# The calls of four compute engines in another order, and four groups of idle products fewer

**Profile.** The page is one execution under the profiler, slowest core; times in us unless marked ns, Lnnn a source line. Parts: engine busy times, 40 slices in busy tenths (PEclk is TensorE's granted clock), DMA queues, the critical chain, the costliest instruction groups (busy, mean ns, idle before and its releaser), DMA issues. The chain is left out here.

```text
span 196.3 us, 3772 instructions; the slowest of 8 cores (195.5 to 196.3 us)
## 1 busy us (share of the span) xinstructions
PE 186.7 (95%) x1279; PEld 169.4 (86%) x1279; DVE 142.1 (72%) x379; ACT 135.1 (69%) x284; POOL 107.7 (55%) x152
## 2 busy tenths in 40 slices
PE   4999989999999999999999999998978999999994
PEld 4989878788998898989989989898968998899794
DVE  2489898989687293596698576379565997798752
ACT  3527959779998984689999959863598346723410
POOL 4312089664255657683445976556866447945600
PEclk9999999999999999999999999999999999999999
DMA  4999100098000000003003002104200000000033
GB/s 119 268 243 350 44 0 0 3 252 199 9 2 0 0 5 0 0 2 110 0 0 110 0 0 56 56 0 121 95 3 0 0 0 0 3 0 3 4 105 107
DMA packets 8802, 11.13 MB, mean 57 GB/s; under 512 B 968, under 2 KB 6736, under 8 KB 8656
## 3 DMA queue, kind: packets, MB, share of 16 engines
q1 hardware_dynamic: 8784, 10.90, 19.3%
HBM read 9.85 MB, written 1.05 MB: 56 GB/s over the span
## 5 line engine op out<-in xcount | busy, mean ns | idle before, releaser
L1296 DVE TENSOR_TENSOR pT_lo<-banks,pT_hi 128x512 fp32r<-128x512 f32 x40 | 26.5, 682 | 10.0 <-ACT pT_hi L820 10.0
L892 ACT ACTIVATE p<-p,nm 128x512 f32<-128x512 f32 x40 | 28.5, 722 | 0.1
L1254 DVE CUSTOM_DVE_ANT_0 q<-mask,banks,some 128x512 f32<-128x512 bf16 x36 | 25.1, 742 | 4.5 <-issue 2.1
L1689 POOL TENSOR_TENSOR h_lo<-yb,h_hi 128x512 fp32r<-128x512 f32 x14 | 18.0, 1294 | 14.4 <-ACT h_hi L820 14.4
L820 ACT ACTIVATE pT_hi<-banks 128x512 fp32r<-128x512 f32 x40 | 22.6, 596 | 4.1 <-PE banks L554 3.6
L1684 POOL TENSOR_SCALAR yb<-yb 128x512 f32<-128x512 f32 x20 | 12.5, 630 | 23.3 <-ACT yb L917 23.3
L554 PE MATMUL banks<-ident,p 128*128 128x128 f32 x144 | 19.3, 275 | 0.4 <-DVE pT_lo L1296 0.4
L917 ACT ACTIVATE yb<-banks 128x512 f32<-128x512 f32 x20 | 11.4, 593 | 11.4 <-PE banks L415 11.4
L871 ACT ACTIVATE p<-q,f1col 128x512 f32<-128x512 f32 x28 | 18.6, 721 | 0.1
L413 PE MATMUL banks<-Wo_hi,h_hi 128*128 128x256 f32 x64 | 18.4, 287 | 0.0
L554 PEld LDWEIGHTS banks<-ident,p 128*128 128x128 f32 x144 | 16.1, 140 | 2.2 <-DVE pT_lo L1296 1.3
(11 more groups left out here) (218 smaller groups left out, 607.0 us busy)
## 6 DMA issues: line engine op xcount, KB each, us to landing
p<-adj SPq DMA_DIRECT2D x2, 512.0 KB, 7.4
xb<-x SPq DMA_DIRECT2D x2, 512.0 KB, 10.1
p<-L_gnn_W_out SPq DMA_DIRECT2D x1, 1024.0 KB, 12.7
turned_heads<-W_heads_turned SPq DMA_DIRECT2D x1, 768.0 KB, 11.7
xa<-x SPq DMA_DIRECT2D x2, 256.0 KB, 3.7
y<-L_gnn_W_heads SPq DMA_DIRECT2D x2, 256.0 KB, 6.8
yb<-L_gnn_W_heads SPq DMA_DIRECT2D x2, 256.0 KB, 11.4
xa<-adj_turned SPq DMA_DIRECT2D x1, 512.0 KB, 5.0
```

The costliest lines, as they stand in the source:

```text
L892: nc.scalar.activation(p[:, t, :], p[:, t, :], ACT.Exp, bias=nm[:, n % 2, t:t + 1], accum_out=rsum[:, t:t + 1]).then_inc(unit_exp, 1)
L1254: nc.vector.tensor_tensor_reduce(out=q[:, t, :], in0=mask[:, t, :], in1=psum("row", n)[:, :], scale=some[:, t:t + 1] if n else 1.0, scalar ...
L1296: tt(pT[1][:, jt, :], psum(tr_step(n), jt)[:, :], f32(pT[0][:, jt, :]), ALU.subtract).then_inc(probs_lo, 1)
L1689: tt(lo, part, f32(hi), ALU.subtract).then_inc(elu_lo_made, 1)
```

**Old kernel.**

- time, median of 3 runs: 198.32 us (198.22 to 198.35)
- the profiled execution's own time: 198.15 us
- its span, slowest core: 196.3 us (the cores: 195.5 to 196.3)
- granted TensorE clock: 1.000 on seven cores, 0.998 on one
- PE busy: 186.7 us (95%), 1279 matrix instructions
- DVE, ACT, POOL busy: 142.1, 135.1, 107.7 us (72, 69, 55%)

**Task.**

```python
def _gat_heads(x, adj, W, a):                     # W: [H,F,O], a: [H,2O]
    Wh = einsum('bnf,hfo->bhno', x, W)
    f1 = einsum('bhno,ho->bhn', Wh, a[:, :O]);  f2 = einsum('bhno,ho->bhn', Wh, a[:, O:])
    e = f1[:, :, :, None] + f2[:, :, None, :]
    e = where(e > 0, e, 0.01 * e)
    e = where(adj[None, None] > 0, e, -1e9)
    return einsum('bhnm,bhmo->bhno', softmax(e, axis=-1), Wh)

def layer0(h):                                    # 4 heads, then one output head on the 1024 features
    h = elu(_gat_heads(h, adj, W_heads, a_heads)) -> [B, N, 4*256]
    out = elu(_gat_heads(h, adj, W_out[None], a_out[None])[:, 0])
    y = relu(out @ w1 + b1) @ w2 + b2 + out
    return (y - mean) / sqrt(var + 1e-5) * ln_gamma + ln_beta

def layer1(h):                                    # deg = adj.sum(axis=1)
    return deg * (h @ Wi.T + b) + adj @ (h @ Wj.T)

x = x + layer0(relu(layernorm(x)))                # x: [16, 512, 256], adj: [512, 512]
x = x + layer1(relu(layernorm(x)))
```

**Change tried.** On TensorE, ScalarE, VectorE and GpSimd the calls below the helper functions stand in another order. The helpers, and so every instruction, wait and buffer of a call, are the same. Four `idle_*` calls are gone: `idle_attention(4)` twice and `idle_between(3)` twice, 14 of 84 idle products; the other idle groups ahead of `project(0, 1, 0)` are partly moved. The list of the DMA queue is the same. The diff has TensorE's part whole and of the other engines the beginning; further down their lists are reshuffled in the same manner.

```diff
@@ -685,29 +685,27 @@
     last.then_inc(sums_psum, 1)
 
 idle_first(8)
+idle_first(4)
 idle_first(8)
 idle_nodes(0, 6)
-idle_nodes(1, 8)
-idle_scales(4)
+idle_first(4)
 idle_scales(4)
 spread_first_vectors()
-idle_first(4)
 make_hT(0)
-idle_first(4)
+idle_nodes(1, 8)
 first_row()
 project_first(0)
 project_first(1)
+idle_scales(4)
+project(0, 1, 0)
 weigh(1)
-project(0, 1, 0)
-idle_attention(4)
 weigh(2)
 weigh(3)
 project(0, 1, 1)
 feature_rows(0)
 transposes(0, 0)
-idle_attention(4)
+project(0, 2, 0)
 spread(1)
-project(0, 2, 0)
 transposes(0, 1)
 project(0, 2, 1)
 feature_columns(0)
@@ -718,11 +716,9 @@
 feature_rows(1)
 project(0, 3, 0)
 feature_columns(1)
-idle_between(3)
+spread(3)
 transposes(1, 0)
-idle_between(3)
 idle_between(4)
-spread(3)
 idle_between(4)
 transposes(1, 1)
 attention(1, 0)
@@ -730,41 +726,41 @@
 project(0, 3, 1)
 project(1, 0, 0)
 transposes(2, 0)
+out_project(0, 0)
 spread(4)
-out_project(0, 0)
 transposes(2, 1)
 attention(2, 0)
 project(1, 0, 1)
-project(1, 1, 0)
 attention(2, 1)
 spread(5)
 transposes(3, 0)
 out_project(0, 1)
+project(1, 1, 0)
+project(1, 1, 1)
 transposes(3, 1)
 attention(3, 0)
+project(1, 2, 0)
+spread(6)
+transposes(4, 0)
 attention(3, 1)
-project(1, 1, 1)
-transposes(4, 0)
+project(1, 2, 1)
+transposes(4, 1)
 out_project(0, 2)
-spread(6)
-transposes(4, 1)
+project(1, 3, 0)
+transposes(5, 0)
+spread(7)
 attention(4, 0)
+attention(4, 1)
+transposes(5, 1)
+project(1, 3, 1)
 out_project(0, 3)
-project(1, 2, 0)
-attention(4, 1)
-project(1, 2, 1)
-transposes(5, 0)
-project(1, 3, 0)
-spread(7)
-transposes(5, 1)
+transposes(6, 0)
 attention(5, 0)
 attention(5, 1)
-transposes(6, 0)
-project(1, 3, 1)
+spread(8)
+transposes(6, 1)
 out_project(1, 0)
-transposes(6, 1)
 attention(6, 0)
-spread(8)
 attention(6, 1)
 transposes(7, 0)
 out_project(1, 1)
...
@@ -1039,108 +1035,109 @@
 split_hT(1, 0)
 split_hT(1, 1)
 exps(1, (2, 3))
-feature_rows(1)
 elu_exp(0, 0)
 elu_exp(0, 1)
+feature_rows(1)
+leaky(2, (0, 1))
 feature_columns(1)
-values_hi(0, 3, 0)
 prob_hi(1, 0)
 prob_hi(1, 1)
-leaky(2, (0, 1))
+leaky(2, (2, 3))
 prob_hi(1, 2)
+prob_hi(1, 3)
+adjacency_float(0)
 elu_hi(0, 0)
-leaky(2, (2, 3))
-elu_hi(0, 1)
-prob_hi(1, 3)
 exps(2, (0, 1))
 exps(2, (2, 3))
+values_hi(0, 3, 0)
 leaky(3, (0, 1))
+elu_hi(0, 1)
+values_hi(0, 3, 1)
+leaky(3, (2, 3))
+prob_hi(2, 0)
+prob_hi(2, 1)
...
@@ -1473,30 +1469,30 @@
 make_mask(0)
 make_mask(1)
 masked(0, 0)
+rows_with_edges(0)
+maximum(0, 0)
+split_own_wa()
+values_lo(0, 0, 0)
 masked(0, 1)
-rows_with_edges(0)
 rows_with_edges(1)
-values_lo(0, 0, 0)
-maximum(0, 0)
+inverse(0, 0)
+normalise_rows(0, (0, 1))
 values_lo(0, 0, 1)
+values_lo(0, 1, 0)
+maximum(0, 1)
+split_wa()
 node_statistics()
-maximum(0, 1)
-inverse(0, 0)
-split_own_wa()
-split_wa()
-normalise_rows(0, (0, 1))
 inverse(0, 1)
 normalise_rows(0, (2, 3))
-values_lo(0, 1, 0)
+values_lo(0, 1, 1)
 feature_lo(0)
 prob_lo(0, 0)
+prob_lo(0, 1)
 masked(1, 0)
-prob_lo(0, 1)
...
@@ -1788,70 +1784,71 @@
 def zero_featrow():
     nc.gpsimd.memset(featrow[1][:, :].bitcast(F32), 0.0).then_inc(ids_made, 1)
 
+zero_featrow()
 first_node_scales(0)
 first_node_scales(1)
 weights_lo(0)
 weights_lo(1)
 weights_lo(2)
 node_scales()
+normalise_nodes()
 split_late(0)
 split_late(1)
-normalise_nodes()
 split_late(2)
 weights_lo(3)
-zero_featrow()
+split_late(3)
 elu_less(0, 0)
-split_late(3)
 elu_less(0, 1)
 elu_lo(0, 0)
 elu_lo(0, 1)
+split_adjacency(0)
 elu_less(1, 0)
 elu_less(1, 1)
+elu_lo(1, 0)
+elu_lo(1, 1)
...
```

More of the change, by code:

```diff
@@ L1017, in _ @@
             values_hi(0, 0, 0)
-            values_hi(0, 0, 1)
-            first_column(1)
             leaky(0, (0, 1))
             exps(0, (0, 1))
+            values_hi(0, 0, 1)
+            values_hi(0, 1, 0)
+            first_column(1)
             leaky(0, (2, 3))
             exps(0, (2, 3))
-            values_hi(0, 1, 0)
             weights_hi(2)
+            values_hi(0, 1, 1)
             feature_rows(0)
@@ L1029, in _ @@
             prob_hi(0, 2)
-            values_hi(0, 1, 1)
+            prob_hi(0, 3)
             values_hi(0, 2, 0)
             weights_hi(3)
-            prob_hi(0, 3)
             values_hi(0, 2, 1)
@@ L1054, in _ @@
-            prob_hi(1, 3)
             exps(2, (0, 1))
             exps(2, (2, 3))
+            values_hi(0, 3, 0)
             leaky(3, (0, 1))
+            elu_hi(0, 1)
[3 more added lines that the diff above has]
+            prob_hi(2, 1)
             elu_exp(1, 0)
-            values_hi(0, 3, 1)
+            elu_exp(1, 1)
             exps(3, (0, 1))
[L1061 to L1064, removed]
@@ L1065, in _ @@
             exps(3, (2, 3))
+            values_hi(1, 0, 0)
             prob_hi(2, 2)
+            elu_hi(1, 0)
+            elu_hi(1, 1)
+            adjacency_float(1)
             prob_hi(2, 3)
-            values_hi(1, 0, 0)
-            elu_hi(1, 0)
             leaky(4, (0, 1))
-            elu_hi(1, 1)
             values_hi(1, 0, 1)
-            exps(4, (0, 1))
             leaky(4, (2, 3))
-            exps(4, (2, 3))
-            elu_exp(2, 0)
             prob_hi(3, 0)
             prob_hi(3, 1)
+            elu_exp(2, 0)
@@ L1079, in _ @@
             elu_exp(2, 1)
+            exps(4, (0, 1))
+            exps(4, (2, 3))
+            elu_hi(2, 0)
             values_hi(1, 1, 0)
-            adjacency_float(0)
+            values_hi(1, 1, 1)
             prob_hi(3, 2)
-            leaky(5, (0, 1))
-            elu_hi(2, 0)
             prob_hi(3, 3)
             elu_hi(2, 1)
+            leaky(5, (0, 1))
+            exps(5, (0, 1))
+            leaky(5, (2, 3))
+            exps(5, (2, 3))
+            prob_hi(4, 0)
+            prob_hi(4, 1)
@@ L1087, in _ @@
+            values_hi(1, 2, 0)
             elu_exp(3, 0)
-            leaky(5, (2, 3))
-            prob_hi(4, 0)
             elu_exp(3, 1)
-            values_hi(1, 1, 1)
-            prob_hi(4, 1)
+            values_hi(1, 2, 1)
+            prob_hi(4, 2)
+            leaky(6, (0, 1))
+            leaky(6, (2, 3))
+            prob_hi(4, 3)
             elu_hi(3, 0)
             elu_hi(3, 1)
[L1095 to L1098, removed]
@@ L1099, in _ @@
-            leaky(6, (2, 3))
-            exps(5, (2, 3))
-            values_hi(1, 2, 0)
             exps(6, (0, 1))
+            degrees(0)
             exps(6, (2, 3))
+            prob_hi(5, 0)
+            prob_hi(5, 1)
+            prob_hi(5, 2)
+            prob_hi(5, 3)
             elu_exp(4, 0)
+            message_weights_hi(0)
             elu_exp(4, 1)
-            values_hi(1, 2, 1)
-            prob_hi(5, 0)
+            leaky(7, (0, 1))
+            leaky(7, (2, 3))
+            values_hi(1, 3, 0)
@@ L1108, in _ @@
+            values_hi(1, 3, 1)
+            elu_hi(4, 0)
+            elu_hi(4, 1)
+            prob_hi(6, 0)
             out_values(0, 0)
-            prob_hi(5, 1)
-            values_hi(1, 3, 0)
-            prob_hi(5, 2)
             out_values(0, 1)
[L1113 to L1119, removed]
+            message_weights_hi(1)
             prob_hi(6, 1)
-            adjacency_float(1)
@@ L1122, in _ @@
-            values_hi(1, 3, 1)
+            exps(7, (0, 1))
+            exps(7, (2, 3))
+            prob_hi(6, 2)
             elu_exp(5, 0)
             elu_exp(5, 1)
-            exps(7, (0, 1))
+            prob_hi(6, 3)
             elu_hi(5, 0)
-            prob_hi(6, 2)
-            exps(7, (2, 3))
-            prob_hi(6, 3)
             elu_hi(5, 1)
@@ L1132, in _ @@
             elu_exp(6, 0)
+            elu_exp(6, 1)
             prob_hi(7, 0)
             prob_hi(7, 1)
[L1135 to L1138, removed]
+            degrees(1)
             prob_hi(7, 2)
+            exps(8, (0, 1))
             prob_hi(7, 3)
@@ L1142, in _ @@
             elu_hi(6, 1)
-            exps(8, (0, 1))
+            leaky(8, (2, 3))
             exps(8, (2, 3))
@@ L1151, in _ @@
             prob_hi(8, 2)
-            degrees(1)
             prob_hi(8, 3)
@@ L1157, in _ @@
             elu_exp(8, 1)
+            elu_hi(8, 0)
+            leaky(9, (3,))
             out_values(1, 0)
-            elu_hi(8, 0)
+            elu_hi(8, 1)
             out_values(1, 1)
             exps(9, (0,))
-            elu_hi(8, 1)
-            leaky(9, (3,))
             exps(9, (1,))
+            ffn_relu(0, 0)
             exps(9, (2, 3))
-            ffn_relu(0, 0)
             relu_hi(0, 0)
@@ L1171, in _ @@
             prob_hi(9, 2)
+            prob_hi(9, 3)
             relu_hi(0, 1)
-            prob_hi(9, 3)
             elu_exp(9, 0)
@@ L1180, in _ @@
             relu_hi(1, 0)
-            elu_hi(9, 1)
             normalise_new(0, 1)
@@ L1184, in _ @@
             message_hi(0, 1)
+            elu_hi(9, 1)
             split_h3T(0, 1)
@@ L1466, in _ @@
             first_node_shifts(0)
+            split_avec()
             first_node_shifts(1)
-            split_avec()
             weigh_first()
@@ L1508, in _ @@
             feature_lo(1)
-            maximum(2)
```

(155 more changed lines are left out.)

5 lines of the change are left out of this document (2 added, 3 removed).

**Outcome.** Run time went up by 2.7%.

| | before | after |
|---|---|---|
| time, median | 198.3 us (198.01 to 198.74, 10 runs) | 203.47 us (202.99 to 205.33, 9 runs) |
| ratio | | 1.0271, 95% interval 1.0245 to 1.0298 |
| the profiled execution's own time | 198.15 us | 203.99 us |
| its span, slowest core | 196.3 us | 202.1 us |
| middle of the eight cores' spans | 195.85 us | 200.85 us |

A forecast was written before the change was run, and what follows sets the result against it. The prediction took TensorE, nearly gapless from about 12 to 137 us, to bound the kernel where the change acts. It summed 198.3 - 1.65 (idle products) + 0.7 (waits) - 0.3 (last messages and sums) = 197.0 us, range 195.3 to 198.9 us.

The forecast's parts named there:

- What leaves its list comes off the span: TensorE, about 12 to 137 us: nearly gapless, so 14 removed idle products save 1.65 us unless a new wait replaces them.
- The sum: Whole kernel: 198.3 - 1.65 + 0.7 - 0.3 = 197.0 us.
- I take off 0.7 us for waits of this kind: Unit 2's transposes: ScalarE, full and converting the adjacency first, makes TensorE wait; 0.7 us of the gain given back.
- The stretch of 130 to 150 us ... which the new order hardly shortens: 130 to 150 us, TensorE busy 17.44 us: set by unit 9's chain, which the new order hardly shortens.
- The 0.3 us expected from the last messages and sums: Last messages and sums: copies come earlier there, a gain of 0.3 us.
- The way to the other side: Units 2 to 4: adjacency conversions and projections delay softmax, TensorE waits about 3 us, 199.5 us; slower by over 0.2%: 0.22.

**Why the prediction was wrong.**

**The main cause.** The change made the kernel 5.2 us slower (198.3 to 203.47 us, ratio 1.0271), and the largest share, 3.0 us, comes from the order of ScalarE's, VectorE's and GpSimd's calls behind unit 7, where TensorE's list is the same in both kernels. With that part of the three lists put back the ratio to the kernel before fell to 1.0075, and the stretch from unit 7's transposes to the end from 79.92 to 76.91 us (76.85 us before). The same late order put alone on the kernel before cost 3.3 us from unit 8's transposes to the end, with the clock at full.

Two pieces of the 3.0 us were isolated. GpSimd's work now meets VectorE's in unit 8, so four normalisations take 3.13 instead of 1.68 us and two subtractions 2.17 instead of 1.29 us, and TensorE waits for them; holding GpSimd back gave 1.3 us at that place and 0.8 us at the end. A relu of 0.83 us stands between the exponentials of the last unit, and the last two normalisations behind it then ran beside a GpSimd subtraction, in 1.92 instead of 0.88 us; putting the relu behind the exponentials removed both and gave 0.8 us. The other 1.4 us of the 3.0 weren't isolated; by the starts of TensorE's calls 1.2 us of the loss arise behind the first `ffn_down` (43.44 us from there to the end, 42.28 before), in the layer norms, messages and sums.

Of the rest of the loss 1.25 us of the middle core's span sit in one place in the middle, at the maximum of unit 4, again two VectorE operations that met GpSimd's: from the first attention to unit 7's transposes it was 87.44 us, with two of GpSimd's calls swapped 85.92 us, and 85.41 us in the kernel before. With the late part and this place put right the middle of the cores was at 196.35 us, 0.5 us above the kernel before (0.3 us above it on the same chip). The time of the slowest core, 200.61 us, stayed 0.67% above it by the ratio, as single cores still lost their clock for longer.

**"What leaves its list comes off the span."** This step failed. The sum took 1.65 us for 14 idle products because TensorE followed without gaps from 12 to 137 us. TensorE was indeed 1.66 us early at its first row (1.24 us on the core with its full clock), but none of the 14 stood ahead of that row, so this lead is another matter; other idle groups ahead of it were moved. Eight of the 14 stood between the first row and the first attention (four idle products were moved in there), six between that and the second attention. On the core with its full clock the first of these stretches took 19.08 us (19.01 before) and the second 14.80 us (14.01 before): nothing came off. In the place of the idle products stood a wait of 0.99 us for the first rows of the softmax and one of 1.05 us for the feature row of graph 1. Each stood behind VectorE's normalisations, of which the first two took 1.80 us there (0.87 before) beside a GpSimd subtraction and the next four 2.52 us (1.68 before), again with GpSimd at work. No run took this apart, so how much of the two waits is GpSimd's and how much the chain would have needed anyway is open. A list without gaps proved only that something was issued, and part of what was issued were the fillers themselves.

**"I take off 0.7 us for waits of this kind."** The term of the sum that was mis-sized. The place was nearly right: the prediction expected the wait at unit 2's transposes, and it stands at unit 2's attention, 1.2 to 1.3 us long and worth 1.25 us of span. But the mechanism was another. The prediction put it on ScalarE, filled by the adjacency's conversion of an estimated 1.1 us (measured 1.07). In the trace with the late part put back VectorE came to the low parts of unit 2 only at 64.40 us, although ScalarE had the first of them ready at 61.3 us: until 62.1 us it masked rows, and then two operations of 128x4 elements, 0.17 us each by themselves, took 1.02 and 1.20 us. With GpSimd's two subtractions moved away from them they took 0.17 us each and the wait was gone, the conversion still in place. The row that ScalarE was busy for 19.41 of 20 us pointed at the wrong engine; in the changed kernel it is busy for 17.29 us there.

**"The stretch of 130 to 150 us ... which the new order hardly shortens."** The step that cost most. The prediction asked only whether the new order shortens the chain of unit 9, and not what it puts into it: behind unit 7 the time came out 3.3 us above the sum, half of the 6.5 us by which it missed, and 1.9 us of loss came up before the first `ffn_down`, where TensorE waited for the rows of units 8 and 9 and the low part of unit 7's output. The change moved the relu into the middle of the last exponentials, and it moved `add_beta(1)`, GpSimd's work on graph 1, from 165.8 us, where it ran in the kernel before, to the place of unit 8's normalisation; neither was priced. The 0.3 us expected from the last messages and sums came out with the other sign: from `make_h3T(0, 0)` to the end took 33.45 instead of 32.74 us.

**The way to the other side** named 199.5 us by conversions and projections put forward. The direction was the one that came, with a quarter of the size and the wrong engine, and it was given 0.22; the time lies 4.6 us above the range.

**GpSimd beside VectorE** is the mechanism that no sentence of the prediction had. The rows of the kernel before held it: four normalisations of unit 8 took 0.42 us each with GpSimd mostly idle, and one small operation of 128x4 elements took 1.21 us, at 104.67 us, while GpSimd subtracted (104.58 to 105.86 us). The Trainium skill, "SBUF — State Buffer", section "Who interferes with whom", states that VectorE and GpSimd share one pair of SBUF ports, which one instruction holds to its end, and that a VectorE instruction with two SBUF inputs (against a GpSimd instruction that reads SBUF), or in a two-port mode, is subject to it, one with at most one SBUF input outside these modes not. The traces agree: each of the two small operations ended where one of GpSimd's subtractions did (at 64.47 and 64.46 us for the second), the normalisations and the subtractions from SBUF grew, and the 40 low parts with one operand in PSUM kept 682 and 683 ns.

**The clock.** It was taken as 1.00 throughout. In the changed kernel 24 products of 2 columns follow each other for 2.7 to 3.2 us, where the kernel before had twelve products of 256 columns and four idle ones between 8 and 16 of them. On the slowest core the granted clock fell during these products, on most others just behind them, and it stayed at half (0.50, the lower of its two levels) for an estimated 3.2 to 3.6 us on six cores (for one of them (1 - 0.991) x 200.7 / 0.5 = 3.6) and 6.9 us on the slowest ((1 - 0.983) x 202.1 / 0.5). That wasn't the main cause: with the clock kept by the old order and eight idle products the kernel took 203.86 us, a ratio of 1.0282, and the core that kept its clock by itself still had a span of 200.5 us. Most of the short loss hides in the wait for the first softmax: a core with it began its first attention at 30.66 us and had a span of 200.7 us, the core without at 30.24 us. The longer one doesn't hide: the slowest core stands 1.25 us above the middle one (202.1 against 200.85 us), and of the nine executions of the changed kernel the three with a core at 0.983 took 204.09 to 205.33 us, the six without 202.99 to 203.62 us. In the kernel with the late part and the maximum of unit 4 put right it is most of what is left: 199.59 to 201.38 us with such a core, 198.54 and 198.6 us without one, which is as short as the kernel before took on that chip (198.3 to 200.03 us).

**What to carry to other kernels.**

When calls are reordered on several engines, go through the places where TensorE waits or nearly waits, and ask of each what now stands ahead of it in the other engines' lists; a call moved into a chain that TensorE waits for delays all that stands behind it, and can push the next step beside another engine's work, as the relu did. Ask besides what GpSimd does while VectorE works on operands that all lie in SBUF: the same VectorE instructions cost 10.5 us more here, 4.9 us of it in the normalisations, and at the places shown GpSimd's work had moved beside them; swapping GpSimd's order at one of them gave back 1.25 us of span. Before the removal of idle work is booked as a gain, look whether it filled a wait, and look at the granted clock behind the place.

**What the runs showed of the hardware.**

- Two VectorE operations of 128x4 elements, 0.17 us each, took 1.02 and 1.20 us beside GpSimd subtractions of 1.27 us and ended with them; four normalisations of 128x512 took 1.68 us with GpSimd mostly idle and 3.13 us beside GpSimd.
- By the profile TensorE was busy without a gap with 24 products of 2 columns, and during them or just behind them it still lost its clock: 0.41 instead of 0.28 us for a product of 256 columns. One core of eight kept its clock with the same list.
- A higher busy time isn't more work: with 14 idle products fewer TensorE's busy time rose from 186.7 to 187.7 us on the slowest cores, the one of the changed kernel with its clock at half for 6.9 us; on the core with its full clock it was 184.8 us, against 186.1 us on the same core before.
